# Turning and scaling the attention outputs of seven units behind the last row maximum, with three places for the turned tiles

## The chip, the cores and the metric

The kernel runs on all eight cores of one Trainium2 chip. Each core computes one of eight sequences (1024 tokens of 256 features) with its own copy of the weights; the cores exchange nothing. The metric is the device time of the slowest core in microseconds, as a median over runs.

Five engines work side by side on a core and meet only at semaphores: TensorE (PE) multiplies matrices into the eight banks of PSUM, VectorE (DVE), ScalarE (ACT) and GpSimd (POOL) work elementwise, SyncE (SP) starts transfers. Each engine takes its own instructions strictly in the order in which the program lists them, so an instruction that waits holds up all that stand behind it on that engine.

## The reference

Four blocks follow each other, each with a residual: linear attention with a feed-forward part, a small expanding network, a softmax attention with 16 heads, and eight experts. The change lies in the softmax attention and in what joins it to the experts:

```python
q = (x @ Wq + bq).reshape(B, S, H, Dh)
latent = x @ Wl + bl
k = (latent @ Wk + bk).reshape(B, S, H, Dh)
v = (latent @ Wv + bv).reshape(B, S, H, Dh)
scores = jnp.einsum('bihd,bjhd->bhij', q, k) * SCALE
attn = jax.nn.softmax(scores, axis=-1)
out = jnp.einsum('bhij,bjhd->bihd', attn, v).reshape(B, S, D)
out = out @ Wo + bo                     # x = x + out, then
h = jax.nn.silu(gate) * up              # eight experts, weighted by a router
e_out = jnp.einsum('beti,eid->betd', h, Wd)
```

## The kernel before

The softmax attention is cut into 8 units: unit u holds 4 of the 16 heads (group u // 2) and one half of the 512-token columns of queries (`ib` = u % 2, so even units are the first half of the tokens, odd ones the second). Two streams of tiles run through it.

**Row tiles.** A softmax needs the largest score of each query. TensorE computes the scores with queries on the partitions (`row_tile`, L1232), 32 tiles of 128x512 per unit, 256 in all, into a ring of four banks; VectorE reduces each to a column of maxima (`row_max_of`, L1652), and a row tile may start only when the reduction four tiles earlier is done. After the 32nd tile of a unit VectorE folds the maxima in three short instructions (`unit_maxima`, L1670 to L1675).

**Column tiles.** TensorE computes the scores again with keys on the partitions, the maximum already subtracted in the product (`column_tile`, L1294), into a ring of three banks; ScalarE takes the exponential (L1000); TensorE multiplies the values by it (`values`, L1306), where a column of ones beside the values yields the sum of the exponentials. Four column tiles make a burst, 8 bursts a unit, 64 bursts (0 to 63) in all. The list of TensorE's work is written by hand: in burst n four column tiles alternate with four row tiles, then come the values of burst n - 1. Row tiles run 50 + 4n ahead, so burst 52 holds the last two. From burst 53 on column tiles use two banks more.

ScalarE does three more things on the way: it copies the maxima of the next unit (`maxima_to_rows`, L970, in the seventh burst of a unit), copies the finished output of a unit from its one bank to `oT` (`out_of_unit`, L981, behind the first burst of the next unit), and rounds a down-projection weight of an expert to half precision (`hi_part`, L828, once per unit); GpSimd subtracts to get the low part of it (`lo_parts`, L683).

**Turning and scaling.** `oT` holds outputs with features on the partitions and one sum per head. For each unit VectorE turns the 32x32 blocks (`invert_sums`: transpose L1683 into `turned`, then a reciprocal L1686 of the sums), `scale_outputs` multiplies by the reciprocal and splits into a high and a low half-precision part (L547, L550, L552), and VectorE turns the parts back (`turn_back`, L1694). There is one place for all of it, `turned` and `turned_parts` in `r2`. For units 0 to 5 `scale_outputs` is GpSimd's, for units 6 and 7 VectorE's. A table puts these steps between the row maxima:

```python
INVERT_AFTER, SPREAD_AFTER = 2 * MAX_TILES + 20, 6      # MAX_TILES = 32 row tiles per unit
inverses = [(INVERT_AFTER + MAX_TILES * u + lag, make, u) for u in range(UNITS - 1)
            for lag, make in ((0, invert_sums), (SPREAD_AFTER, turn_back))]
```

So the turn of unit u stands behind row maximum 84 + 32u and its turn back six later; those of units 0 to 5 fall among the 256 row maxima, that of unit 6 behind them.

**The joint to the experts.** In bursts 58 and 59 TensorE projects the outputs of the first half of the tokens (`out_attention`, L1316), 16 products each; burst 58 waits for `att1_done`, the count of turned-back units. VectorE adds the residual and takes the statistics (`residual3`), normalizes (L1449) for TensorE's transposes in burst 62. Unit 7 is turned after that, and everything of the second half of the tokens and the experts follows.

## Time and profile before

| | us |
|---|---|
| median of 3 runs | 497.62 (496.95 to 498.49) |
| profiled execution, its own time | 498.37 |
| its span on the slowest core, core 6 | 496.6 |
| spans of the eight cores | 490.6 to 496.6 |

The profile is of one execution, on core 6. A span runs from the first to the last instruction of a core; 1.8 us of the execution's own time lie outside it. The attention with softmax takes from about 152 to 356 us of the span. "Busy" says how long an engine had an instruction under way; since an instruction may start before the one ahead of it has ended, durations overlap by some hundredths, and the pace of an engine is best read from the starts of successive rows.

### The profile page before, as it was taken

The page shows a single profiled execution, that of the slowest core. Times are in us where ns is not written, and L with a number is a line of the kernel's source. Part 1 is how long each engine was busy: PE and PEld are TensorE (multiplying, and loading weights), DVE is VectorE, ACT ScalarE, POOL GpSimd, SP SyncE. Part 2 cuts the span into 40 slices and gives each one's busy share as a digit, 9 for nine tenths or more (in the row PEclk, how much of TensorE's full clock was granted, in tenths as well). Part 3 has the DMA queues.
Part 4 walks back from the last instruction along what each step waited for, and adds up shares of the span by engine and source line. Part 5 has one row for each costly group of instructions (what it writes and reads, how often), then busy time and mean ns, then how long its engine had stood idle before and what let it go on. Part 6 is the DMA issues. An engine that isn't in the chain of part 4 may idle for free.

```text
span 496.6 us, 6925 instructions; the slowest of 8 cores (490.6 to 496.6 us)
## 1 busy us (share of the span) xinstructions
PE 428.7 (86%) x2588; PEld 199.1 (40%) x2588; DVE 346.0 (70%) x678; ACT 264.9 (53%) x470; POOL 153.0 (31%) x153
## 2 busy tenths in 40 slices
PE   1698699696687879988889889899889999999997
PEld 1357447274342211212222222123344665566656
DVE  5854839637785998999999999944473873444435
ACT  2665271733643116888888988897724323222240
POOL 2999439951322000020210202110032223222330
PEclk9999889978577756999999999999997999999999
DMA  7993000001001341000000000000000000000002
GB/s 207 273 268 65 1 1 1 0 1 42 1 12 35 76 98 37 24 1 24 0 24 24 1 22 1 24 2 2 1 0 1 1 0 1 0 3 1 0 1 84
DMA packets 16595, 16.92 MB, mean 34 GB/s; under 512 B 2865, under 2 KB 15026, under 8 KB 16562
## 3 DMA queue, kind: packets, MB, share of 16 engines
q1 hardware_dynamic: 16394, 16.37, 12.2%
q8 instruction: 20, 0.33, 0.3%
q10 hardware_dynamic: 168, 0.11, 0.1%
q14 instruction: 13, 0.11, 0.1%
HBM read 12.16 MB, written 1.05 MB: 27 GB/s over the span
## 4 chain that ended last, share of the span: by engine, by line
DVE 39%; PE 36%; ACT 7%; POOL 5%; DMA 5%; SPq 4%; issue 3%; ACTq 0%; DVEq 0%; POOLq 0%
DVE row_max L1652 26%; PE bank L1058 25%; DMA q_stack<-in_L_ffn_Wu_dram 4%; ACT r L1000 3%; SPq L561 3%; DVE r L1449 2%; PE bank L1306 2%; DVE r L1570 2%; PE bank L1294 2%; PE bank L1232 1%; PE bank L1072 1%; PE bank L1316 1%; POOL k_stack L763 1%; POOL rstd L723 1%; POOL x_tok L758 1%
## 5 line engine op out<-in xcount | busy, mean ns | idle before, releaser
L1652 DVE TENSOR_REDUCE row_max<-bank 128x1 f32<-128x512 f32 x256 | 154.5, 677 | 3.8 <-PE bank L1232 3.8
L1000 ACT ACTIVATE r<-bank 128x512 f32<-128x512 f32 x256 | 131.3, 606 | 22.2 <-PE bank L1294 22.1
L1232 PE MATMUL bank<-k_stack,q_stack 64*128 64x512 f16 x256 | 91.8, 422 | 8.2 <-DVE row_max L1652 4.8
L1294 PE MATMUL bank<-q_stack,k_stack 64*128 64x512 f16 x256 | 76.5, 390 | 13.4 <-ACT r L1000 6.6
L1306 PE MATMUL bank<-r 128*32 128x512 f32 x512 | 69.1, 612 | 2.3 <-ACT r L1000 1.3
L819 POOL TENSOR_TENSOR r<-r 128x512 f16<-128x512 f32 x32 | 37.5, 1173 | 79.8 <-ACT r L1020 79.8
L1013 ACT ACTIVATE r<-bank 128x512 f32<-128x512 f32 x32 | 19.0, 597 | 77.3 <-PE bank L1058 77.3
L1724 DVE TENSOR_TENSOR r<-r,bank 128x512 f32<-128x512 f32 x32 | 21.8, 685 | 46.5 <-PE bank L1058 45.3
L1294 PEld LDWEIGHTS bank<-q_stack,k_stack 64*128 64x128 f16 x256 | 18.2, 94 | 85.1 <-ACT r L1000 67.1
L1058 PE MATMUL bank<-xT,wg_hi 128*128 128x512 f16 x128 | 44.2, 387 | 1.0 <-DVE xT L1469 0.7
L1058 PE MATMUL bank<-xT,wu_hi 128*128 128x512 f16 x128 | 43.9, 384 | 0.0
L1058 PE MATMUL bank<-wd_hi,r 128*128 128x256 f16 x256 | 42.3, 273 | 0.0
L1072 PE MATMUL bank<-ident,r 128*128 128x128 f32 x72 | 15.2, 382 | 29.8 <-DVE r L1449 29.8
L1232 PEld LDWEIGHTS bank<-k_stack,q_stack 64*128 64x128 f16 x256 | 20.5, 95 | 42.7 <-DVE row_max L1652 31.6
L1058 PE MATMUL bank<-wd_lo,r 128*128 128x256 f16 x128 | 34.9, 273 | 0.0
L1820 DVE SCALAR_TENSOR_TENSOR r<-bank,route,r 128x256 f32<-128x256 f32 x56 | 24.5, 479 | 12.9 <-PE bank L1058 12.9
L547 POOL TENSOR_TENSOR r<-r,sums_inv 128x256 f32<-128x256 f32 x6 | 3.7, 619 | 87.5 <-DVE sums_inv L1686 87.5
L1058 PEld LDWEIGHTS bank<-wd_hi,r 128*128 128x128 f16 x256 | 25.1, 98 | 4.3
L1072 PEld LDWEIGHTS bank<-ident,r 128*128 128x128 f32 x72 | 12.2, 197 | 33.9 <-DVE r L1449 18.8
L1058 PE MATMUL bank<-xT,wg_lo 128*128 128x512 f16 x64 | 24.8, 387 | 0.0
L720 POOL TENSOR_TENSOR var_eps<-mv,eps 128x4 f32<-128x4 f32 x8 | 1.6, 198 | 74.6 <-DVE mv L1437 74.6
L1058 PE MATMUL bank<-xT,wu_lo 128*128 128x512 f16 x64 | 24.5, 383 | 0.0
(224 smaller groups left out, 708.5 us busy)
## 6 DMA issues: line engine op xcount, KB each, us to landing
k_stack<-in_L_ffn_Wg_dram SPq DMA_DIRECT2D x1, 2048.0 KB, 12.4
q_stack<-in_L_ffn_Wu_dram SPq DMA_DIRECT2D x1, 2048.0 KB, 19.7
q_stack<-r SPq DMA_DIRECT2D x18, 64.0 KB, 2.3
k_stack<-r SPq DMA_DIRECT2D x18, 64.0 KB, 2.2
x_tok<-in_L_attn_x_dram SPq DMA_DIRECT2D x4, 256.0 KB, 4.5
wd_hi<-in_L_attn_w_dram SPq DMA_DIRECT2D x1, 1024.0 KB, 10.7
wd_lo<-in_L_attn_w_dram SPq DMA_DIRECT2D x1, 1024.0 KB, 14.1
r<-in_L_ffn_Wd_dram SPq DMA_DIRECT2D x4, 256.0 KB, 2.8
```

The lines of the kernel that those rows point to most:

```text
L561: sp.dma_start(dst, src).then_inc(split.loaded, 16)
L819: pool.tensor_tensor(h_moe[1][:, of % 2, m, at], silu[:, j % 4, :], h_moe[0][:, of % 2, m, at], ALU.subtract).then_inc(hmoe_lo_done, 1)
L1000: act.activation(probs[:, tile % P_SLOTS, :], col_bank((exp_done, tile + 1))[:], ACT.Exp, scale=SCALE).then_inc(exp_done, 1)
L1013: act.activation(silu[:, j % 4, :], bank[4 + 2 * (j % 2)][:], ACT.Silu).then_inc(silu_done, 1)
L1058: last = pe.matmul(out_ap, stationary[0](ps, c), moving(pm, c), start=(k == 0), stop=(k == len(terms) - 1))
L1072: last = pe.transpose(bank[T_BANK[n] + KC * i + c][:, t * P:(t + 1) * P], (n_tok[:, HT * i + t] if normed is None else normed[:, t]) [:, c ...
L1232: pe.matmul(bank[row_bank_of(n)][:], qs[rows, g, hh % PH, it * P:(it + 1) * P], ks[rows, g, hh % PH, jb * NB:(jb + 1) * NB], start=True, s ...
L1294: pe.matmul(col_bank((exp_done, tile + 1))[:], ks[rows, g, hh % PH, jt * P:(jt + 1) * P], qs[rows, g, hh % PH, ib * NB:(ib + 1) * NB], sta ...
L1306: last = pe.matmul(bank[OUT_BANK][32 * hh:32 * hh + 32, :], v_aug[:, jt, GH * g + hh, :], probs[:, (n * GH + hh) % P_SLOTS, :], start=(jt ...
L1652: dve.tensor_reduce(row_max[:, u % 2, it, hh, jb:jb + 1], bank[row_bank_of(n)][:], AX_X, ALU.max)\
L1724: dve.tensor_tensor(silu[:, j % 4, :], silu[:, j % 4, :], bank[5 + 2 * (j % 2)][:], ALU.mult).then_inc(hmoe_done, 1)
L1820: dve.scalar_tensor_tensor(out=moe_acc[:, t, :], in0=bank[t // 2][:, (t % 2) * D:(t % 2 + 1) * D], scalar=route_w[:, t, e:e + 1], in1=(moe ...
```

## The change

All steps of turning and scaling of units 0 to 6 leave the row maxima and stand behind the last of them, in the order of units 0, 2, 4, 1, 6, 3, 5; unit 7 stays where it was. `turned`, `turned_parts` and `sums_inv` get three places in turn, so that the next unit can be turned while GpSimd still scales the last. GpSimd scales units 0 to 6 (before: 0 to 5), and does so after all eight low parts of the experts' weights. Burst 58 waits for five turned units (0, 2, 4, 1, 6) instead of seven. The turning back of units 3 and 5 stands around `residual3(0)`.

```diff
-INVERT_AFTER, SPREAD_AFTER = 2 * MAX_TILES + 20, 6
+TURN_ORDER = (0, 2, 4, 1, 6, 3, 5, 7)
+TURN_PLACES = 3
+EVEN_TURNED = 1 + TURN_ORDER.index(6)
...
-        turned = view(r2, 1024, NB, "p (b c) -> p b c", c=BLOCK)
+        turned_at = [view(r2, at, NB, "p (b c) -> p b c", c=BLOCK) for at in (1024, 2048, 2560)]
...
-            for e in range(2):
-                lo_parts(split_d[e])
-            for u in range(UNITS):
-                if u < UNITS - 2:
-                    scale_outputs(pool, u)
-                if u + 2 < EXPERTS:
-                    lo_parts(split_d[u + 2])
+            for split in split_d:
+                lo_parts(split)
+            for k in range(UNITS - 1):
+                scale_outputs(pool, k)
...
-                        pe.wait_ge(att1_done, UNITS - 1)
+                        pe.wait_ge(att1_done, EVEN_TURNED)
...
-            def invert_sums(u):
+            def invert_sums(k):
+                u, place = TURN_ORDER[k], k % TURN_PLACES
                 g, ib = divmod(u, IB)
                 dve.wait_ge(o_done, u + 1)
...
-                if u >= UNITS - 2:
+                if k == UNITS - 1:
...
-                for at, make, unit in inverses:
-                    if n == at:
-                        make(unit)
-            for at, make, unit in inverses:
-                if at >= UNITS * MAX_TILES:
-                    make(unit)
+            invert_sums(0)
+            for k in range(1, UNITS - 2):
+                invert_sums(k)
+                turn_back(k - 1)
...
-            for tp in range(2):
-                residual3(tp)
+            invert_sums(UNITS - 2)
+            turn_back(UNITS - 3)
+            residual3(0)
+            turn_back(UNITS - 2)
+            residual3(1)
```

VectorE in one unit of row maxima, before (L1652 is a row maximum, `r<-r` the turning and the turning back):

```order
L1652 TENSOR_REDUCE row_max<-bank 128x1 [waits m16_done,rows_full]
L1652 TENSOR_REDUCE row_max<-bank 128x1 [waits rows_full] x20
L1683 STREAM_TRANSPOSE r<-r 128x512 [waits o_done]
L1686 RECIPROCAL sums_inv<-r 128x16 [waits o_turned]
L1652 TENSOR_REDUCE row_max<-bank 128x1 [waits rows_full] x6
L1694 STREAM_TRANSPOSE r<-r 128x512 [waits o_lo_done]
L1652 TENSOR_REDUCE row_max<-bank 128x1 [waits rows_full] x5
L1670 TENSOR_REDUCE head_max<-row_max 128x16 [waits mT_full,rows_max_done]
```

The same unit on VectorE after the change (lines are one higher):

```order
L1653 TENSOR_REDUCE row_max<-bank 128x1 [waits m16_done,rows_full]
L1653 TENSOR_REDUCE row_max<-bank 128x1 [waits rows_full] x31
L1671 TENSOR_REDUCE head_max<-row_max 128x16 [waits mT_full,rows_max_done]
L1673 TENSOR_SCALAR m<-head_max 128x16 [waits max_step]
L1676 SCALAR_TENSOR_TENSOR m<-head_max,m 128x16 [waits max_step]
```

Two transposes and a reciprocal have left each of the six units from the third on; nothing else in them moved.

VectorE behind the last row maximum, before, up to the second residual:

```order
L1675 SCALAR_TENSOR_TENSOR m<-head_max,m 128x16
L1683 STREAM_TRANSPOSE r<-r 128x512
L1686 RECIPROCAL sums_inv<-r 128x16
L547 TENSOR_TENSOR r<-r,sums_inv 128x16x16
L550 CAST r<-r 128x16x16
L552 TENSOR_TENSOR r<-r 128x16x16
L1694 STREAM_TRANSPOSE r<-r 128x512
L1715 TENSOR_TENSOR x_tok<-bank,x_tok 128x512
L1430 BN_STATS bn<-x_tok 128x6 x2
L1715 TENSOR_TENSOR x_tok<-bank,x_tok 128x512
```

The same place after the change. The piece begins with the turn of unit 3; ahead of it stand the turn of unit 0, and four times the turn of the next unit (2, 4, 1, 6) with the turning back of the one before it:

```order
L1685 STREAM_TRANSPOSE r<-r 128x512
L1688 RECIPROCAL sums_inv<-r 128x16
L1696 STREAM_TRANSPOSE r<-r 128x512
L1685 STREAM_TRANSPOSE r<-r 128x512
L1688 RECIPROCAL sums_inv<-r 128x16
L1696 STREAM_TRANSPOSE r<-r 128x512
L1713 TENSOR_TENSOR x_tok<-bank,x_tok 128x512
L1431 BN_STATS bn<-x_tok 128x6 x2
L1696 STREAM_TRANSPOSE r<-r 128x512
L1713 TENSOR_TENSOR x_tok<-bank,x_tok 128x512
```

Seven turns and seven turns back stand there instead of one of each, and VectorE's own three scaling instructions of unit 6 are gone to GpSimd.

## Rows read from the trace of the kernel before

**Rows 1.** The page: its header, and the shares of the chain by line.

```profile
span 496.6 us, 6925 instructions; the slowest of 8 cores (490.6 to 496.6 us)
...
DVE row_max L1652 26%; PE bank L1058 25%; DMA q_stack<-in_L_ffn_Wu_dram 4%; ACT r L1000 3%; SPq L561 3%; DVE r L1449 2%; PE bank L1306 2%; DVE r L1570 2%; PE bank L1294 2%; PE bank L1232 1%; PE bank L1072 1%; PE bank L1316 1%; POOL k_stack L763 1%; POOL rstd L723 1%; POOL x_tok L758 1%
```

**Rows 2.** Chain that ended last, around burst 50: start us, us, what.

```profile
307.62 11.46 DVE row_max L1652 x19
...
319.08 0.39 PE bank L1294
```

**Rows 3.** DVE in order of time, one unit: start, us, line, out<-in, count.

```profile
214.07 0.70 DVE L1683 STREAM_TRANSPOSE r<-r 128x512 f32<-128x512 f32 x1
214.81 0.25 DVE L1686 RECIPROCAL sums_inv<-r 128x16 f32<-128x16 f32 x1
214.98 3.61 DVE L1652 TENSOR_REDUCE row_max<-bank 128x1 f32<-128x512 f32 x6
218.50 0.70 DVE L1694 STREAM_TRANSPOSE r<-r 128x512 f16<-128x512 f16 x1
219.13 3.04 DVE L1652 TENSOR_REDUCE row_max<-bank 128x1 f32<-128x512 f32 x5
...
222.73 12.64 DVE L1652 TENSOR_REDUCE row_max<-bank 128x1 f32<-128x512 f32 x21
```

**Rows 4.** ACT in order of time, 196 to 238 us; [idle before <-releaser].

```profile
197.24 2.06 ACT L1000 ACTIVATE r<-bank 128x512 f32<-128x512 f32 x4 [0.33 <-PE bank L1294]
...
212.33 2.06 ACT L1000 ACTIVATE r<-bank 128x512 f32<-128x512 f32 x4
214.72 2.06 ACT L1000 ACTIVATE r<-bank 128x512 f32<-128x512 f32 x4 [0.33 <-PE bank L1294]
217.40 2.06 ACT L1000 ACTIVATE r<-bank 128x512 f32<-128x512 f32 x4 [0.62 <-PE bank L1294]
...
235.93 2.06 ACT L1000 ACTIVATE r<-bank 128x512 f32<-128x512 f32 x4 [0.33 <-PE bank L1294]
```

**Rows 5.** All engines in order of time, burst 7, where nothing is turned.

```profile
206.91 0.39 PE L1294 MATMUL bank<-q_stack,k_stack 64*128 64x512 f16 x1
...
207.34 2.06 ACT L1000 ACTIVATE r<-bank 128x512 f32<-128x512 f32 x4 [0.37 <-PE bank L1294]
...
207.99 0.39 PE L1294 MATMUL bank<-q_stack,k_stack 64*128 64x512 f16 x1 [0.25 <-ACT r L1000]
...
208.31 1.07 PE L1306 MATMUL bank<-r 128*32 128x512 f32 x8
...
209.31 0.39 PE L1294 MATMUL bank<-q_stack,k_stack 64*128 64x512 f16 x1
```

**Rows 6.** DVE in order of time behind the last row maximum.

```profile
328.74 0.18 DVE L1675 SCALAR_TENSOR_TENSOR m<-head_max,m 128x16 f16<-128x16 f32 x1
337.08 0.71 DVE L1683 STREAM_TRANSPOSE r<-r 128x512 f32<-128x512 f32 x1 [8.16 <-ACT r L981]
...
338.12 0.42 DVE L547 TENSOR_TENSOR r<-r,sums_inv 128x256 f32<-128x256 f32 x1
...
339.37 0.71 DVE L1694 STREAM_TRANSPOSE r<-r 128x512 f16<-128x512 f16 x1
342.20 0.69 DVE L1715 TENSOR_TENSOR x_tok<-bank,x_tok 128x512 f32<-128x512 f32 x1 [2.12 <-PE bank L1316]
```

**Rows 7.** PE in order of time, the first projection in burst 58.

```profile
340.18 0.27 PE L1316 MATMUL bank<-wo_hi,r 128*128 128x256 f16 x1
```

**Rows 8.** POOL in order of time: scaling of unit 0, last low part.

```profile
215.14 0.62 POOL L547 TENSOR_TENSOR r<-r,sums_inv 128x256 f32<-128x256 f32 x1 [11.70 <-DVE sums_inv L1686]
...
216.30 0.67 POOL L552 TENSOR_TENSOR r<-r 128x256 f16<-128x256 f32 x1
...
326.16 1.15 POOL L683 TENSOR_TENSOR wd_lo<-route,wd_hi 128x512 f16<-128x512 f32 x1 [3.08 <-ACT wd_hi L828]
```

**Rows 9.** Busy time by stretch of core 6, with PEclk, the granted TensorE clock.

```profile
367.00:380.00 13.00, 10.03 (x37) 4.60 (x35) 6.88 (x9) 3.53 (x7) 5.70 (x6) 0.74 0.00 0
```

More of the change, by code:

```diff
@@ L227, in build @@
         latT = [r2[0:LATENT + 1, 512 * k:512 * (k + 1)].bitcast(F16) for k in range(2)]
-        turned = view(r2, 1024, NB, "p (b c) -> p b c", c=BLOCK)
-        turned_parts = r2[:, 0:NB // 2].bitcast(F16).rearrange("p (b c) -> p b c", c=BLOCK)
+        turned_at = [view(r2, at, NB, "p (b c) -> p b c", c=BLOCK) for at in (1024, 2048, 2560)]
+        turned_parts_at = [r2[:, NB // 2 * k:NB // 2 * (k + 1)].bitcast(F16).rearrange("p (b c) -> p b c", c=BLOCK)
+                           for k in range(TURN_PLACES)]
         n_router = xT_both[:].bitcast(F32).rearrange("p a c (i w) -> p (a c) i w", i=IB)[:, :, 1, :]
@@ L248, in build @@
                  for k in range(2)]
-        sums_inv = sb("sums_inv", [P, NB // BLOCK])
+        sums_inv_at = sb("sums_inv", [P, TURN_PLACES, NB // BLOCK])
         wait_cell = sb("wait_cell", [P, 4])
@@ L541, in weigh_sums, with scale_outputs @@
                .then_inc(att0_done[t % 2], 1)
-        def scale_outputs(eng, u):
-            scaled, hi, lo = turned[:, :, 0:DH], turned_parts[:, :, 0:DH], turned_parts[:, :, DH:BLOCK]
-            eng.wait_ge(sums_inverted, u + 1)
-            eng.tensor_tensor(scaled, scaled, sums_inv[:].unsqueeze(2).to_broadcast([P, NB // BLOCK, DH]), ALU.mult)\
-                .then_inc(o_scaled, 1)
-            eng.wait_ge(o_scaled, u + 1)
+        def scale_outputs(eng, k):
+            turned, parts = turned_at[k % TURN_PLACES], turned_parts_at[k % TURN_PLACES]
+            scaled, hi, lo = turned[:, :, 0:DH], parts[:, :, 0:DH], parts[:, :, DH:BLOCK]
+            eng.wait_ge(sums_inverted, k + 1)
+            eng.tensor_tensor(scaled, scaled, sums_inv_at[:, k % TURN_PLACES].unsqueeze(2)
+                              .to_broadcast([P, NB // BLOCK, DH]), ALU.mult).then_inc(o_scaled, 1)
+            eng.wait_ge(o_scaled, k + 1)
             eng.tensor_copy(hi, scaled).then_inc(o_hi_done, 1)
-            eng.wait_ge(o_hi_done, u + 1)
+            eng.wait_ge(o_hi_done, k + 1)
             eng.tensor_tensor(lo, scaled, hi, ALU.subtract).then_inc(o_lo_done, 1)
@@ L1677, in unit_maxima, with turn_back @@
                    .then_inc(m16_done, 1)
-            def invert_sums(u):
+            def invert_sums(k):
+                u, place = TURN_ORDER[k], k % TURN_PLACES
                 g, ib = divmod(u, IB)
                 dve.wait_ge(o_done, u + 1)
-                dve.transpose(turned.rearrange("p b c -> p (b c)"), oT[:, g, ib * NB:(ib + 1) * NB])\
+                dve.transpose(turned_at[place].rearrange("p b c -> p (b c)"), oT[:, g, ib * NB:(ib + 1) * NB])\
                     .then_inc(o_turned, 1)
-                dve.wait_ge(o_turned, u + 1)
-                dve.reciprocal(sums_inv[:], turned[:, :, DH]).then_inc(sums_inverted, 1)
-                if u >= UNITS - 2:
-                    scale_outputs(dve, u)
-            def turn_back(u):
-                g, ib = divmod(u, IB)
-                dve.wait_ge(o_lo_done, u + 1)
-                dve.transpose(o_parts(g, ib), turned_parts.rearrange("p b c -> p (b c)")).then_inc(att1_done, 1)
-            inverses = [(INVERT_AFTER + MAX_TILES * u + lag, make, u) for u in range(UNITS - 1)
-                        for lag, make in ((0, invert_sums), (SPREAD_AFTER, turn_back))]
+                dve.wait_ge(o_turned, k + 1)
+                dve.reciprocal(sums_inv_at[:, place], turned_at[place][:, :, DH]).then_inc(sums_inverted, 1)
+                if k == UNITS - 1:
+                    scale_outputs(dve, k)
+            def turn_back(k):
+                g, ib = divmod(TURN_ORDER[k], IB)
+                dve.wait_ge(o_lo_done, k + 1)
+                dve.transpose(o_parts(g, ib), turned_parts_at[k % TURN_PLACES].rearrange("p b c -> p (b c)"))\
+                    .then_inc(att1_done, 1)
             for n in range(EARLY_ROWS[2], UNITS * MAX_TILES):
-                u, r = divmod(n, MAX_TILES)
                 row_max_of(n)
-                if r == MAX_TILES - 1:
-                    unit_maxima(u)
-                for at, make, unit in inverses:
-                    if n == at:
-                        make(unit)
-            for at, make, unit in inverses:
-                if at >= UNITS * MAX_TILES:
-                    make(unit)
+                if n % MAX_TILES == MAX_TILES - 1:
+                    unit_maxima(n // MAX_TILES)
+            invert_sums(0)
+            for k in range(1, UNITS - 2):
+                invert_sums(k)
+                turn_back(k - 1)
             def residual3(tp):
```

## The prediction, written before the changed kernel ran

> **What bounds the kernel now.** I read the chain of work that ended last first, because it says on which engine's pace the time hangs. Its largest share is VectorE's row maxima, 26% [rows 1]; it lies on them through the whole attention and leaves VectorE for TensorE at 319.08 us, shortly before the last of them [rows 2]. VectorE in order of time then shows what it does per unit: row maxima back to back at 0.60 us (21 in 12.64 us), and among them a turn and a turning back [rows 3]. None of those rows has an idle time in brackets. So VectorE sets the pace of this stretch, and each thing taken from it there is a candidate for a gain.
>
> The question is what paces the stretch once VectorE has less to do, so I read the second loop, in a burst where nothing is turned [rows 5]. The first column tile starts at 206.91, its exponential at 207.34 (0.43 later). The fourth column tile must wait for that exponential, since the ring has three banks: 207.99, with ScalarE as its releaser. 0.32 later, at 208.31, come the values, and at 209.31 the next burst begins. TensorE and ScalarE together need 2.40 us per burst with no wait for VectorE in it; VectorE's four row maxima need 4 x 0.60 = 2.39 to 2.40. The two loops are equally long. ScalarE in order of time says the same: with only VectorE's plain work beside it a burst follows the last after 2.39 us (212.33 to 214.72) [rows 4].
>
> That decides the size of the gain. The second loop also has extras per unit: the copy of a unit's output, the copy of the maxima and the weight rounding. Today they hide behind VectorE's turns; afterwards they will not.
>
> **The change, part by part.**
>
> *Turns leave the row maxima.* On VectorE a turn takes 214.98 - 214.07 = 0.91 us of its slots and a turning back 219.13 - 218.50 = 0.63 [rows 3], 1.54 per unit. The six row maxima between them take 3.52 us, 0.07 less than six at 0.60, so some 1.47 is what VectorE would gain per unit. This is the upper bound. The lower and likelier value comes from ScalarE's bursts. With turns a unit takes 235.93 - 214.72 = 21.21 us (eight bursts from the third of one unit to the third of the next). The stretch 197.24 to 214.72 is seven bursts without any turn and holds each of the three extras once: 17.48 us. One plain burst more, 2.39, gives 19.87 us for a unit without turns [rows 4]. Saved per unit: 21.21 - 19.87 = 1.34. I take this one, since it is the real pair of loops measured and not one engine alone; it differs from VectorE's bound by 0.13, which is what the extras take back.
>
> *How many units.* The first turn stands in burst 9 or so, at 214.07; the bursts from 214.72 on come in five full periods until burst 50: 5 x 1.34 = 6.70. Of the sixth pair of turns only the first delay reaches the others, as in the burst from 214.72 to 217.40, 2.68 instead of 2.39: 0.29 [rows 4]. Its turning back stands where hardly a row tile is left to be held up, and the chain has left VectorE by then [rows 2]. Sum 7.0 us off the time at which burst 58 comes. VectorE itself is done a further 0.6 us earlier with respect to the bursts, for it also drops that last turning back.
>
> *Turns behind the last row maximum.* I count in times of the trace before. VectorE is free at 328.92 [rows 6], now at about 328.3. It then waits 8.16 us today for unit 6's output, which ScalarE copies at 337.05; in this hole the turns of units 0, 2, 4 and 1 must fit. Each needs 0.99 us of turn and reciprocal (214.07 to 215.06), then on GpSimd from 215.14 to 216.97, 1.83 us [rows 3, 8], and with 0.08 for a handover 1.91. With three places the turn of the next unit overlaps GpSimd's work, so GpSimd is the pace: 328.3 + 1.07 + 4 x 1.91 = 337.0. GpSimd's last low part ends at 326.16 + 1.15 = 327.3 [rows 8], ahead of the first scaling, which begins at 329.4; its other seven still follow ScalarE's rounding, as now. Unit 6 can be scaled from 337.08 + 1.06 = 338.1 on, so the queue is empty with 1.1 us to spare, and these four units cost nothing. If the hole were gone they would cost all their 7.6 us.
>
> *Unit 6 on GpSimd.* It is on the path to burst 58. Today VectorE scales from 338.12 until the turning back at 339.37, 1.25 us with the handovers, and that starts and takes 0.71, to 340.08; TensorE projects from 340.18 [rows 6, 7]. Now the scaling is 1.83 + 0.08 from 338.14: turning back 340.06 to 340.77, projection at 340.87. **Cost 0.69 us**, on the path, since TensorE starts 0.10 after the turning back ends, so it is that which it waits for. The Trainium skill (GPSIMD Engine Reference, Engine selection) speaks against just this step: it gives two-input elementwise work to VectorE, as GpSimd would be about twice as slow; by that, 2 x 1.25 = 2.5 us, the cost would be about 1.3 us and the time 0.6 us longer than mine. The rows, 0.62 against 0.42 for the same multiply, decide for 0.69 [rows 6, 8].
>
> *Units 3 and 5.* Their turns stand between and are needed only by the second half of the tokens, long after. The turn of unit 3 (0.91) runs while GpSimd scales unit 6. Unit 5's turning back comes after GpSimd is done with unit 3 and then unit 5 is scaled: VectorE is free for the first residual at 341.98 + 0.71 = 342.7, and the projection delivers at 342.20 + 0.69 = 342.9 [rows 6]. Just hidden; the last turning back (0.7) falls into the wait for the second projection, which comes only after another burst and 16 products. I price these at nothing, with up to 0.3 at risk.
>
> *Three places* cost memory only. The lower wait (five instead of seven) costs nothing and is what lets units 3 and 5 come late.
>
> **Sum.** 7.0 - 0.7 = 6.3 us off. Profiled execution 498.37 - 6.3 = 492.1. The median of the runs is 0.75 lower, 497.62, and gives **491.3 us**.
>
> **The rivals.**
>
> *VectorE alone is the pace* (the second loop gives way more than the one stretch shows): 5 x 1.47 + 0.29 - 0.69 = 7.0 off, 490.6. Against it: the loop of [rows 5] has no slack.
>
> *GpSimd slows beside the transposes.* Its 1.83 us was measured beside row maxima, which read PSUM; now the transposes read and write the same SBUF. At 2.4 us a pass four end at 328.3 + 1.07 + 4 x 2.48 = 339.3 instead of 337.0, unit 6 follows until 341.8 and is 2.5 late instead of 0.7: 4.5 off, 493.1. The Trainium skill (GPSIMD Engine Reference, Specifications) has GpSimd share its SBUF interfaces with VectorE, with contention for VectorE instructions in a two-port mode or with two SBUF inputs; the transposes have one input, which speaks against this case, and no row here shows the pair.
>
> *Slower than before, by the same queue.* TensorE stands in burst 58 until five units have gone through GpSimd one by one. It decides once that wait eats 7.0 us: fifth turning back done at 347.1, so 328.3 + 1.07 + 5(x + 0.08) + 0.71 = 347.1, x = 3.3 us a pass. At 3.6 us the time would be 1.5 us longer than before, 499.1. Nothing in the trace comes near: the pass from 215.14 took 1.83 [rows 8].
>
> *The turns were not the pace.* If bursts took 2.65 us on average anyway, only the 0.7 would be left: 498.3. Against it: the bursts from 197.24 to 214.72 take 2.50 on average with all extras [rows 4].
>
> *The clock.* Core 6 had 0.74 of the granted clock from 367 to 380 us [rows 9], all else in the experts' part at the full one. The stretch moves in time. If it fell away, up to 0.26 x 13 = 3.4 us would go; if it doubled, as much would come. I give this no sign, but it widens the range.
>
> **How the numbers follow.** Forecast 0.75 (own range 490.2 to 492.6); VectorE alone 0.10; GpSimd slowed 0.08; not the pace 0.04; slower by the queue 0.03. The measurement can tell 0.3%, 1.5 us, from no change. The first three are all faster by more: 0.93; "not the pace" is within it, 0.04; slower 0.03. Range: the GpSimd case bounds it above at 493.1; below, VectorE alone with half the clock's 3.4 gives 488.9, of which I take most: 489.4.
>
> **What the profile after would show.** No L1685 among the row maxima; VectorE's maxima from one fold of a unit to the next without a gap above 0.2 us; ScalarE's bursts 19.9 us per unit, with waits for VectorE gone from TensorE. Behind them seven turns, GpSimd passes of 1.83 us end to end, the fourth over before unit 6's copy; TensorE's first projection 6.3 us earlier than 340.18, at about 333.9, if core 6's start of the attention is the same. Wrong I would be if a unit took 20.5 us or more (then another wait paces the bursts), if GpSimd's passes grew past 2 us, or if the experts' part changed its length by over 1.5 us, which would be the clock.

## The result, and the profile after

The changed kernel takes **491.98 us** (median of 9 runs, 490.26 to 495.24), the kernel before 497.62 (median of 9 runs, 495.69 to 500.82). The ratio of the two is 0.988, with a 95% interval of 0.9846 to 0.9915: 6.0 us off by the ratio, 5.6 by the medians. Forecast were 491.3 us and 6.3 off, within 489.4 to 493.1. The profiled execution took 492.37 us, its span 490.6 on core 4. The ratios here, and the ratios and medians below, leave out executions in which one die's clock was disturbed.

The page's header, the granted clock in 40 slices, and the shares of the chain, which answer to [rows 1]:

```profile
span 490.6 us, 6925 instructions; the slowest of 8 cores (484.9 to 490.6 us)
...
PEclk9998979979558755999999999999999999999999
...
DVE row_max L1653 26%; PE bank L1059 25%; DMA q_stack<-in_L_ffn_Wu_dram 4%; ACT r L1001 4%; SPq L565 3%; DVE r L1450 2%; PE bank L1307 2%; DVE r L1571 2%; PE bank L1295 1%; PE bank L1233 1%; PE bank L1317 1%; POOL k_stack L767 1%; PE bank L1073 1%; POOL rstd L727 1%; POOL x_tok L762 1%
```

The shares of the chain are those of before. VectorE's row maxima still hold 26%, although they have lost 7 us of delay, and ScalarE has one percent more. The shares agree with two loops of nearly one length: work was taken out of one, and the chain was not handed over to the other. They do not show it by themselves; experiments 5 and 6 do.

VectorE in order of time, one unit from fold to fold; it answers to [rows 3]:

```profile
204.38 19.31 DVE L1653 TENSOR_REDUCE row_max<-bank 128x1 f32<-128x512 f32 x32
223.72 0.19 DVE L1671 TENSOR_REDUCE head_max<-row_max 128x16 f32<-128x32 f32 x1
...
224.25 19.31 DVE L1653 TENSOR_REDUCE row_max<-bank 128x1 f32<-128x512 f32 x32
```

No turn stands between the maxima. From 204.38 to 224.25 a unit takes 19.87 us, of which the maxima take 19.31 without an idle time in brackets. Brackets show only waits of more than 0.15 us, and taken one by one the 32 maxima hold a shorter one. Their starts are 0.60 us apart, but once in a unit, from 216.94 to 217.61, the step is 0.67, because the row tile came late. So VectorE's own work fills about 19.8 of the 19.87 us. ScalarE in the same stretch, as in [rows 4]; the last field is the idle time ahead and what ended it:

```profile
217.57 2.06 ACT L1001 ACTIVATE r<-bank 128x512 f32<-128x512 f32 x4 [0.33 <-PE bank L1295]
219.97 2.06 ACT L1001 ACTIVATE r<-bank 128x512 f32<-128x512 f32 x4 [0.33 <-PE bank L1295]
221.89 0.65 ACT L829 ACTIVATE wd_hi<-r 128x512 f16<-128x512 f32 x1
222.41 2.09 ACT L1001 ACTIVATE r<-bank 128x512 f32<-128x512 f32 x4
...
237.45 2.06 ACT L1001 ACTIVATE r<-bank 128x512 f32<-128x512 f32 x4 [0.33 <-PE bank L1295]
```

217.57 to 237.45 is 19.88 for eight bursts; before it was 21.21 [rows 4]. A plain burst follows the last after 2.40. The burst of 222.41 shows how an extra is absorbed: the rounding of 221.89 falls into the time in which ScalarE would have waited, and the burst comes 2.44 after the one at 219.97. Of the 0.52 between 221.89 and 222.41 only 0.04 is seen.

What TensorE waits for, between 200 and 300 us, by form of instruction (count | busy, mean ns | idle before, releasers), and then the engines' waits from 205 to 305 us (us in total, times, longest):

```profile
L1295 PE MATMUL bank<-q_stack,k_stack 64*128 64x512 f16 x163 | 50.0, 382 | 10.6 <-ACT r L1001 5.3 <-DVE row_max L1653 3.6
```

```profile
PEld bank L1295 <- ACT r L1001: 53.2, 71, 0.9
...
PE bank L1295 <- DVE row_max L1653: 3.9, 10, 0.5
...
PEld bank L1233 <- DVE row_max L1653: 1.6, 6, 0.3
```

The waits of TensorE's column and row tiles for VectorE are few, 3.9 + 1.6 us in 100 us, but they have not gone. In the 100 us of before from 215 on the same view has 12.9 + 2.6 + 1.8 us of them.

VectorE behind the last row maximum, answering to [rows 6]. The piece begins with the first turn:

```profile
323.61 0.70 DVE L1685 STREAM_TRANSPOSE r<-r 128x512 f32<-128x512 f32 x1
...
326.55 0.71 DVE L1696 STREAM_TRANSPOSE r<-r 128x512 f16<-128x512 f16 x1 [1.08 <-POOL r L556]
...
332.91 0.71 DVE L1685 STREAM_TRANSPOSE r<-r 128x512 f32<-128x512 f32 x1 [2.08 <-ACT r L982]
...
335.86 0.71 DVE L1696 STREAM_TRANSPOSE r<-r 128x512 f16<-128x512 f16 x1 [0.50 <-POOL r L556]
...
337.64 0.71 DVE L1696 STREAM_TRANSPOSE r<-r 128x512 f16<-128x512 f16 x1 [0.19 <-POOL r L556]
338.69 0.69 DVE L1713 TENSOR_TENSOR x_tok<-bank,x_tok 128x512 f32<-128x512 f32 x1 [0.33 <-PE bank L1317]
...
342.00 0.69 DVE L1713 TENSOR_TENSOR x_tok<-bank,x_tok 128x512 f32<-128x512 f32 x1 [1.23 <-PE bank L1317]
```

GpSimd in the same stretch, answering to [rows 8]: its last low part, the first two scalings, the fourth one and the last instruction of its pass, and unit 6's:

```profile
321.99 1.15 POOL L687 TENSOR_TENSOR wd_lo<-route,wd_hi 128x512 f16<-128x512 f32 x1 [18.71 <-ACT wd_hi L829]
324.69 0.62 POOL L551 TENSOR_TENSOR r<-r,sums_inv 128x256 f32<-128x256 f32 x1 [1.54 <-DVE sums_inv L1688]
...
326.47 0.62 POOL L551 TENSOR_TENSOR r<-r,sums_inv 128x256 f32<-128x256 f32 x1
...
330.04 0.62 POOL L551 TENSOR_TENSOR r<-r,sums_inv 128x256 f32<-128x256 f32 x1
...
331.20 0.67 POOL L556 TENSOR_TENSOR r<-r 128x256 f16<-128x256 f32 x1
333.99 0.62 POOL L551 TENSOR_TENSOR r<-r,sums_inv 128x256 f32<-128x256 f32 x1 [2.12 <-DVE sums_inv L1688]
```

The four passes from 324.69 to 330.04 follow each other after 1.78 or 1.79 us, with no idle time between. The queue of four is empty at 331.87, and unit 6's scaling can start only at 333.99: 2.12 us to spare. TensorE's first projection, answering to [rows 7]:

```profile
336.67 0.27 PE L1317 MATMUL bank<-wo_hi,r 128*128 128x256 f16 x1 [0.77 <-issue]
```

**Where the time went.** The slowest core is another one now (4, before 6), so I split both spans by ScalarE's exponentials, in us:

| stretch | before, core 6 | after, core 4 |
|---|---|---|
| start to burst 2 | 194.8 | 197.7 |
| bursts 2 to 10 | 19.87 | 19.87 |
| bursts 10 to 58 | 124.15 | 117.12 |
| bursts 58 to 59 | 3.58 | 4.24 |
| bursts 59 to 63 | 10.13 | 10.13 |
| burst 63 to the end | 144.07 | 141.59 |

The three rows from burst 10 to burst 63 hold the change: -7.03, +0.66 and nothing, so **6.4 us off**. Each of the three is within 0.04 of this on all eight cores of its trace. The first and the last row are not the change: within the one trace of after, burst 2 comes between 189.8 and 197.7 us, and the last stretch takes 141.6 to 144.7; in the trace of before they lie between 189.9 and 194.8 and between 141.7 and 144.6. The last one goes with the clock: it takes 141.6 to 141.7 us on the three cores that have a granted clock of 1.00 all through it (5 before, 4 and 6 after), and 142.5 to 144.7 on the other thirteen. By stretches, first core 7 and then core 4 (length, busy PE, PEld, DVE, ACT, POOL, then PEclk, DMA share, GB/s):

```profile
361.00:368.00 7.00, 6.20 (x19) 3.03 (x20) 2.08 (x4) 2.31 (x4) 0.28 (x1) 0.51 0.00 0
```

```profile
361.00:368.00 7.00, 5.33 (x26) 2.24 (x23) 6.21 (x13) 2.23 (x4) 4.53 (x5) 1.00 0.00 0
```

Core 7 had TensorE at about 1.2 GHz there (0.51) and took 144.1 us from burst 63 on, core 4 kept 2.4 GHz (1.00) and took 141.6. These 2.5 us come and go from core to core, in both kernels.

### The profile page after: what moved, and what is told of

It is laid out like the page before. It is cut to its first block, busy times and chain, and to the rows that moved or that the text cites. A ratio compares the mean times of both kernels' runs of the same rounds, so it can differ in the third digit from the quotient of the medians.

```text
span 490.6 us, 6925 instructions; the slowest of 8 cores (484.9 to 490.6 us)
## 1 busy us (share of the span) xinstructions
PE 420.1 (86%) x2588; PEld 197.7 (40%) x2588; DVE 345.9 (71%) x675; ACT 264.7 (54%) x470; POOL 154.6 (32%) x156
## 4 chain that ended last, share of the span: by engine, by line
DVE 37%; PE 35%; ACT 7%; DMA 6%; POOL 5%; SPq 4%; issue 4%; ACTq 0%; DVEq 0%; POOLq 0%
DVE row_max L1653 26%; PE bank L1059 25%; DMA q_stack<-in_L_ffn_Wu_dram 4%; ACT r L1001 4%; SPq L565 3%; DVE r L1450 2%; PE bank L1307 2%; DVE r L1571 2%; PE bank L1295 1%; PE bank L1233 1%; PE bank L1317 1%; POOL k_stack L767 1%; PE bank L1073 1%; POOL rstd L727 1%; POOL x_tok L762 1%
## 5 line engine op out<-in xcount | busy, mean ns | idle before, releaser
L1233 PE MATMUL bank<-k_stack,q_stack 64*128 64x512 f16 x256 | 89.4, 421 | 4.7 <-issue 2.4
L1295 PE MATMUL bank<-q_stack,k_stack 64*128 64x512 f16 x256 | 75.4, 389 | 16.5 <-ACT r L1001 7.2
L687 POOL TENSOR_TENSOR wd_lo<-r,wd_hi 128x512 f16<-128x512 f32 x4 | 4.6, 1156 | 95.5 <-ACT wd_hi L829 95.5
L1821 DVE SCALAR_TENSOR_TENSOR r<-bank,route,r 128x256 f32<-128x256 f32 x56 | 24.5, 480 | 12.9 <-PE bank L1059 12.9
L687 POOL TENSOR_TENSOR wd_lo<-route,wd_hi 128x512 f16<-128x512 f32 x4 | 4.6, 1154 | 63.7 <-ACT wd_hi L829 63.7
```

The costliest lines, as they stand in the source:

```text
L1233: pe.matmul(bank[row_bank_of(n)][:], qs[rows, g, hh % PH, it * P:(it + 1) * P], ks[rows, g, hh % PH, jb * NB:(jb + 1) * NB], start=True, s ...
L1295: pe.matmul(col_bank((exp_done, tile + 1))[:], ks[rows, g, hh % PH, jt * P:(jt + 1) * P], qs[rows, g, hh % PH, ib * NB:(ib + 1) * NB], sta ...
L1821: dve.scalar_tensor_tensor(out=moe_acc[:, t, :], in0=bank[t // 2][:, (t % 2) * D:(t % 2 + 1) * D], scalar=route_w[:, t, e:e + 1], in1=(moe ...
```

## The experiments

Ten kernels ran, in three groups, each beside runs of the kernel before on the same chip. Experiments 1 to 7 and 10 ran on one chip, 8 and 9 on a second. Beside them the kernel before took 499.7 to 500.2 us (medians), not the 497.6 of the first comparison, so the ratios count and not the times. "Unit" is ScalarE's time for eight bursts, from burst 10 on and on cores at full clock, "58 to 59" the time between the first exponentials of these bursts.

| kernel | ratio to before (95%) | unit | 58 to 59 |
|---|---|---|---|
| before | 1 | 21.22 | 3.58 |
| the change | 0.988 (0.9846 to 0.9915) | 19.87 | 4.23 |
| 1 unit 6 on VectorE | 0.9864 (0.9828 to 0.9899) | 19.87 | 3.58 |
| 2 no early turns | 0.9864 (0.9819 to 0.9908) | 19.87 | 3.57 |
| 3 one place | 1.0008 (0.998 to 1.0035) | 19.87 | 10.9 |
| 4 four column banks | 1.0153 (1.0102 to 1.0204) | 20.89 | 4.25 |
| 5 copies, before | 1.0022 (1.0003 to 1.004) | 21.22 | |
| 6 copies, change | 0.9967 (0.9948 to 0.9986) | 20.46 | |
| 7 values earlier | 0.9931 (0.9903 to 0.9958) | 19.99 | 3.75 |
| 8 two places | one execution | 19.87 | 4.23 |
| 9 wait for seven | 1.0007 (0.9967 to 1.0046) | 19.87 | 9.3 to 9.7 |
| 10 GpSimd longer | 1.0106 (1.0071 to 1.0141) | 19.87 | 14.7 to 15.1 |

**Experiment 1: unit 6 scaled by VectorE again.** All else is the change's, but for the places of some turnings back around unit 6's, which move so that VectorE is free for it.

```diff
             for k in range(UNITS - 1):
-                scale_outputs(pool, k)
+                if TURN_ORDER[k] != 6:
+                    scale_outputs(pool, k)
...
-                if k == UNITS - 1:
+                if u >= UNITS - 2:
                     scale_outputs(dve, k)
```

> The changed kernel with unit 6's scaling given back to VectorE; the turning back of unit 1 stands ahead of unit 6's turn, so that nothing is between that turn and its turning back, and the turning back of unit 5 stands behind the statistics of the first four token tiles. My theory, that GpSimd's slower pass on the path to burst 58 costs 0.69 us: TensorE's first projection starts about 0.1 us after its values of burst 57 end, instead of some 0.8 us, and the time is 0.7 us below the changed kernel's (491.98 by its median, so about 491.3; ratio to before near 0.987). Rival, that the projection waits for something else as well (the count of five units as such, or VectorE's longer list): the 0.8 us wait stays, and the time with it.

Measured: 492.87 us, ratio 0.9864. The unit kept its 19.87 (on cores 6 and 7 only from burst 18 on, see the last section), and bursts 58 to 59 fell from 4.23 back to 3.58. VectorE in order of time, from unit 6's turn to its turning back:

```profile
331.21 0.71 DVE L1686 STREAM_TRANSPOSE r<-r 128x512 f32<-128x512 f32 x1 [0.30 <-ACT r L983]
331.96 0.25 DVE L1689 RECIPROCAL sums_inv<-r 128x16 f32<-128x16 f32 x1
332.25 0.43 DVE L551 TENSOR_TENSOR r<-r,sums_inv 128x256 f32<-128x256 f32 x1
332.71 0.29 DVE L554 CAST r<-r 128x256 f16<-128x256 f32 x1
333.03 0.43 DVE L556 TENSOR_TENSOR r<-r 128x256 f16<-128x256 f32 x1
333.49 0.71 DVE L1697 STREAM_TRANSPOSE r<-r 128x512 f16<-128x512 f16 x1
```

Turn to turning back is 333.49 - 331.21 = 2.28 us here, and 335.86 - 332.91 = 2.95 in the change: 0.67. So moving this one pass to GpSimd costs 0.66 and buys nothing. By the trace this version is 0.66 us ahead of the change, the best of all that compute everything; the intervals of the two ratios cannot tell them apart.

**Experiment 2: the turns left out.** The kernel before, in which units 0 to 5 are neither turned nor scaled at all (this part of the computation is missing, and the projection reads the tiles of the last group for all groups); unit 6 stays. The counts that the engines wait for are lowered to fit.

```diff
-                if u < UNITS - 2:
-                    scale_outputs(pool, u)
...
-                    last = pe.matmul(bank[tp][:, t * D:(t + 1) * D], o_parts(g, ib)[:, at:at + P], wo1[part][:, g, :],
+                    last = pe.matmul(bank[tp][:, t * D:(t + 1) * D], o_parts(3, ib)[:, at:at + P], wo1[part][:, g, :],
...
-            inverses = [(INVERT_AFTER + MAX_TILES * u + lag, make, u) for u in range(UNITS - 1)
+            inverses = [(INVERT_AFTER + MAX_TILES * u + lag, make, u) for u in range(UNITS - 2, UNITS - 1)
```

> The kernel before with the turning and scaling of units 0 to 5 left out altogether; the projection then reads the outputs of unit 6 or 7 in place of those of all groups, so the computation is changed there. This is the gain of the change alone, without the work behind the last row maximum. My theory (two loops of equal length): a unit of eight bursts takes 19.87 us instead of 21.21, burst 58 comes 7.0 us earlier, VectorE scales unit 6 as before, so 497.62 - 7.0 = 490.6. Rival, VectorE alone is the pace: a unit takes 19.74, 7.5 us or more. Rival, another wait paces the bursts: 20.5 us or more per unit.

Measured: 493.88 us, ratio 0.9864, the unit at 19.87, bursts 58 to 59 at 3.57. Work that is left out gains no more than work moved behind the last row maximum (experiment 1): from burst 10 to burst 63 the two agree within 0.02 us, so in the hole the turns of four units, and behind it those of two, are free.

**Experiment 3: one place.** Each unit's turning back must be over before the next is turned; so the first residual, too, moves ahead of the turn of unit 5 (not in the lines shown).

```diff
-TURN_PLACES = 3
+TURN_PLACES = 1
...
-            invert_sums(0)
-            for k in range(1, UNITS - 2):
+            for k in range(UNITS - 2):
                 invert_sums(k)
-                turn_back(k - 1)
+                turn_back(k)
```

> The changed kernel with one place for the turned tiles instead of three: each unit is turned, scaled by GpSimd and turned back before the next is turned. My theory: a unit then takes 0.99 + 1.91 + 0.71, 3.6 us, and the four units ahead of unit 6 need 14.5 us, while its output is there 8.9 us behind the last row maximum; unit 6 follows until 18.1. TensorE's wait in burst 58 grows from 0.8 to about 6.3 us, and of the gain of 5.6 to 6.3 us next to nothing is left: 497.5, ratio near 1.00. Rival, that the hole behind the row maxima is wide enough anyway: no longer than the changed kernel, 492.

Measured: ratio 1.0008, the gain is gone. The unit is still 19.87; all that the trace shows as lost lies behind the last row maximum. VectorE on core 7:

```profile
326.94 0.71 DVE L1696 STREAM_TRANSPOSE r<-r 128x512 f16<-128x512 f16 x1 [1.94 <-POOL r L556]
...
330.47 0.71 DVE L1696 STREAM_TRANSPOSE r<-r 128x512 f16<-128x512 f16 x1 [1.94 <-POOL r L556]
...
341.06 0.71 DVE L1696 STREAM_TRANSPOSE r<-r 128x512 f16<-128x512 f16 x1 [1.93 <-POOL r L556]
```

A unit takes 3.53 us instead of 1.79, since turn, pass and turning back follow each other, and VectorE stands 1.94 us of each. The fifth is turned back at 341.77. Bursts 58 to 59 take 10.9 us, 6.7 more than in the change, while TensorE's wait grew only from 0.77 to 5.57 us, by 4.8. The rest is in the projection itself, whose products run at another speed. TensorE on core 7, and the stretch's granted clock:

```profile
341.88 0.37 PE L1317 MATMUL bank<-wo_hi,r 128*128 128x256 f16 x1 [5.57 <-issue]
...
345.03 0.42 PE L1317 MATMUL bank<-wo_lo,r 128*128 128x256 f16 x1
```

```profile
340.00:342.00 2.00, 0.12 (x1) 0.14 (x2) 0.94 (x2) 0.00 (x0) 0.95 (x2) 0.50 0.00 0
342.00:344.00 2.00, 2.00 (x11) 1.36 (x10) 0.62 (x2) 0.00 (x0) 1.12 (x3) 0.50 0.00 0
```

During the wait the granted clock fell to 0.50, 1.2 GHz, and stayed there through the 16 products: 341.88 to 345.03 is 15 steps of 0.21 us, where after has 336.67 to 338.30, 15 of 0.11, so 16 x 0.10 = 1.6 to 1.7 us more. 4.8 + 1.7 is within 0.2 of the 6.7. Bursts 59 to 63 take another 0.7 more, 10.9 instead of 10.13. The Trainium skill (TensorE: Matmul & The Clock Gate, Part 1) has the half rate as the level to which an idle TensorE falls back; by that rule a long stall before dense work is paid twice, and the trace agrees, 0.50 against 1.00.

**Experiment 4: four column banks.** The disputed second loop, given a fourth bank for the column tiles, which the row tiles lose.

```diff
-ROW_BANK, COL_BANK, OUT_BANK = (0, 1, 4, 5), (2, 3, 7), 6
+ROW_BANK, COL_BANK, OUT_BANK = (0, 1, 4), (2, 3, 7, 5), 6
...
-LATE_BURST, LATE_COL_BANK = 53, (4, 5)
+LATE_BURST, LATE_COL_BANK = 53, (4,)
```

> The changed kernel with four banks for column tiles and three for row tiles, instead of three and four. My theory is that the wait of the fourth column tile for the first exponential makes TensorE's and ScalarE's loop 2.40 us a burst. With four banks this wait is gone, so the extras of ScalarE can be caught up and a unit falls from 19.87 to VectorE's own 19.75 us: up to 0.8 us less in all, 491.2. Rival: with three banks VectorE runs out of row tiles while TensorE is in the values of a burst (1.0 us, with at most 1.7 row maxima in it): VectorE shows idle time in every burst, a unit takes over 20.2 us and the time is over 494.

Measured: ratio 1.0153, slower than before. The unit is 20.89 on six cores; on two, whose granted clock was 0.81 until 270 us, it was 22.95 for that time. VectorE in order of time on core 0:

```profile
211.31 16.41 DVE L1653 TENSOR_REDUCE row_max<-bank 128x1 f32<-128x512 f32 x26 [0.24 <-PE bank L1233]
...
232.20 8.25 DVE L1653 TENSOR_REDUCE row_max<-bank 128x1 f32<-128x512 f32 x13 [0.24 <-PE bank L1233]
```

A row maximum comes every 16.41 / 26 = 0.63 us on average, where the change has 19.31 / 32 = 0.60: with three banks a row tile waits for the maximum of the tile three before it, and this wait lies on TensorE, where the column tiles queue behind it. In 100 us from 205 on TensorE's row tiles wait 26.9 + 5.8 us for VectorE here, and 1.6 in the change. The rival held. It doesn't free the second loop and test it; it shows that the row side needs its four banks, each of which VectorE empties in 0.60.

The unit alone does not make this kernel slower than before, since 20.89 is still under 21.22, and bursts 10 to 58 take 122.1 us, 2.1 less than before. It loses ahead of them. Burst 2 comes at 197.7 to 201.5 us here and at 189.1 to 195.9 in experiment 1 on the same chip; on core 0 the eleventh row maximum starts 13.6 us behind the first here and 9.5 there. On the two cores with the clock of 0.81, which are the slowest of the profiled execution, another 4.4 us come in bursts 10 to 58. What holds the first row maxima was not examined.

**Experiments 5 and 6: the same load on ScalarE, before and after.** Two copies (L1011, 1.17 us together) in each unit's third burst, in the kernel before and in the change.

```diff
+                if r == 2 and 0 < u < UNITS - 1:
...
+                    for half in range(2):
+                        act.activation(spare[:, half], wkv0[0][:, half], ACT.Copy).then_inc(spare_done, 1)
```

> The kernel before with two more copies of 128x512 on ScalarE behind the third burst of each of units 1 to 6 (some 0.96 us of its time, nothing reads them). My theory, that under the turns VectorE is the only pace and the other loop has slack: ScalarE's idle time of 0.62 us in the next burst takes most of it, the rest goes into VectorE's waiting rows; a unit stays at 21.2 to 21.4 us and the time within 1 us of before. Rival, that TensorE's and ScalarE's loop is the pace in the kernel before too: the unit grows by 0.34 us or more, 2 us and more in all.

> The changed kernel with the same two copies per unit. My theory, that without the turns the extras of ScalarE are no longer hidden: of 0.96 us only the 0.33 of idle time in the next burst is covered, so a unit grows by 0.6, from 19.87 to 20.5 us, 3.8 us in all over six units, and the ratio to before rises from 0.988 to about 0.996. Rival, that VectorE alone is the pace there: nothing or nearly nothing, under 0.15 us per unit.

Measured: the kernel before takes 21.22 per unit without the copies and with them, and 0.29 more in all from burst 10 to 58, which comes behind burst 50; ratio 1.0022. In the change the unit goes from 19.87 to 20.46, bursts 10 to 58 from 117.12 to 120.64; ratio 0.9967. So 0.59 per unit where VectorE carries no turns, nothing where it does. ScalarE of the change with copies, and then VectorE later in the same unit, core 2:

```profile
218.36 2.06 ACT L1003 ACTIVATE r<-bank 128x512 f32<-128x512 f32 x4 [0.33 <-PE bank L1302]
220.29 1.17 ACT L1011 ACTIVATE spare<-wkv_hi 128x512 f16<-128x512 f16 x2
221.32 2.08 ACT L1003 ACTIVATE r<-bank 128x512 f32<-128x512 f32 x4
```

```profile
223.78 1.29 DVE L1660 TENSOR_REDUCE row_max<-bank 128x1 f32<-128x512 f32 x2 [0.50 <-PE bank L1240]
```

From 218.36 to 221.32 is 2.96, not 2.40. The copies begin at 220.29, 1.93 after the four exponentials; of a plain burst 0.47 is left, and the copies hold ScalarE until 221.32, 1.03. So 0.56 stays. VectorE, which had no wait in brackets in a unit of the change, now stands 0.50 us for a row tile of TensorE. This is the pair that shows the second loop at work: the turns of before covered it, and after the change it is bare.

**Experiment 7: the values earlier.** Experiment 1's kernel, in which a burst's values stand ahead of its fourth column tile.

```diff
+                    if n and hh == GH - 1:
+                        values(n - 1)
                     column_tile(n, hh)
...
-                if n:
-                    values(n - 1)
```

> The kernel of the first experiment (unit 6's scaling on VectorE), and in each burst the values of the burst before stand ahead of the fourth column tile instead of behind the last row tile. My theory: the fourth column tile needs the first exponential, about 1.03 us behind the first column tile, and the values' 1.0 us now lie in that wait; TensorE's and ScalarE's loop falls from 2.40 to about 2.1 us a burst, ScalarE catches up its extras, and VectorE's row maxima alone are the pace: a unit takes 19.75 us instead of 19.87, 0.7 us less in all, and with the first experiment's 0.66 about 490.6 (ratio 0.985). Rival, that the gap of 1.0 us now in the row tiles starves VectorE: idle time in its row maxima and a unit of more than 19.87.

Measured: ratio 0.9931, slower than experiment 1; the unit 19.99 instead of 19.87. My theory fell. TensorE on core 0:

```profile
226.81 0.39 PE L1296 MATMUL bank<-q_stack,k_stack 64*128 64x512 f16 x1 [0.26 <-ACT r L1002]
226.81 0.39 PE L1234 MATMUL bank<-k_stack,q_stack 64*128 64x512 f16 x1
227.13 1.06 PE L1308 MATMUL bank<-r 128*32 128x512 f32 x8
```

After the values three column tiles find free banks, and the fourth waits 0.26 for an exponential, as the one at 207.99 did before [rows 5]. The order only turns the loop by one tile: three banks are three banks, wherever the values stand. Bursts 10 to 58 took 1.5 us more and 59 to 63 0.8; on cores 2 and 3, whose granted clock was 0.81 until 270 us, bursts 10 to 58 took another 5.4.

**Experiment 8: two places.** `TURN_PLACES = 2`, nothing else.

> The changed kernel with two places for the turned tiles instead of three. My theory: when unit k + 1 is turned, unit k - 1 has been turned back and only unit k is at GpSimd, so the third place is never needed: GpSimd's passes stand end to end as with three, TensorE's wait in burst 58 is the same 0.8 us (exponentials of burst 59 start 4.23 us behind those of burst 58) and the time that of the changed kernel. Rival, that a third place takes up some lateness: gaps between GpSimd's passes and a longer wait.

Measured in one execution, so without a ratio: span 493.5, unit 19.87, bursts 58 to 59 4.23. The four passes in the hole began at 324.77, 326.56, 328.34 and 330.13 on core 4: the spacing of 1.79 is that of three places. By this trace the third place buys nothing; one less than two costs everything (experiment 3).

**Experiment 9: wait for seven.** Burst 58 waits for seven units again, and the turns of 3 and 5 stand ahead of the first residual.

```diff
-EVEN_TURNED = 1 + TURN_ORDER.index(6)
+EVEN_TURNED = UNITS - 1
...
-            residual3(0)
             turn_back(UNITS - 2)
+            residual3(0)
```

> The changed kernel with burst 58 waiting for seven turned units instead of five; the turning back of units 3 and 5 stands ahead of the first residual. This undoes the lower wait alone. My theory: two more passes of GpSimd, 1.79 us each as the trace after shows, come before the projection: the exponentials of burst 59 start 4.23 + 3.6 = 7.8 us behind those of burst 58, and the ratio to before rises from 0.988 to about 0.995. Rival, that units 3 and 5 are through in time anyway: 4.3 us and 0.988.

Measured: ratio 1.0007, so no gain is left that can be told from none, where 0.995 was expected. VectorE's turning back of the last of the seven on core 3, and the first residual:

```profile
339.06 0.71 DVE L1696 STREAM_TRANSPOSE r<-r 128x512 f16<-128x512 f16 x1 [1.07 <-POOL r L556]
343.55 0.69 DVE L1713 TENSOR_TENSOR x_tok<-bank,x_tok 128x512 f32<-128x512 f32 x1 [3.78 <-PE bank L1317]
```

TensorE waits 4.33 us, 3.6 more than in the change, as two passes of 1.79 say. Then the projection runs at a granted clock of 0.50 like that of experiment 3, and takes 1.7 us more; bursts 58 to 59 are 5.1 to 5.5 longer than in the change, and 59 to 63 up to 0.7. The lowered wait is therefore as much a part of the gain as the moved turns.

**Experiment 10: GpSimd longer.** Two subtractions on GpSimd, whose result nothing reads, ahead of each pass of the change.

```diff
             for k in range(UNITS - 1):
...
+                for half in range(2):
+                    pool.tensor_tensor(spare[:, half], wkv0[0][:, 0], wkv0[0][:, 1], ALU.subtract)
                 scale_outputs(pool, k)
```

> The changed kernel with two idle subtractions of 128x512 on GpSimd ahead of each of its seven scaling passes, 2.3 us more a pass by the rows of the low parts. This is the rival of my prediction by which the queue through GpSimd makes the kernel slower than before, forced. By its sum: a pass takes 4.1 us, five of them with the turn and the turning back 22.9 us behind the last row maximum instead of 13.0, so TensorE's wait in burst 58 grows by some 9.9 us and the time comes out above before: about 501.9, ratio 1.009. If the hole behind the row maxima were wider than I think: less, down to 492.

Measured: ratio 1.0106, slower than before. On core 2 bursts 58 to 59 took 14.85, 10.6 more than in the change. VectorE's first two turnings back on core 2, and TensorE's first projection:

```profile
326.95 0.71 DVE L1704 STREAM_TRANSPOSE r<-r 128x512 f16<-128x512 f16 x1 [3.31 <-POOL r L558]
...
330.96 0.71 DVE L1704 STREAM_TRANSPOSE r<-r 128x512 f16<-128x512 f16 x1 [2.42 <-POOL r L558]
```

```profile
343.78 0.37 PE L1325 MATMUL bank<-wo_hi,r 128*128 128x256 f16 x1 [9.71 <-issue]
```

A pass takes 4.01 us. TensorE stands 9.71 us, 8.9 more than in the change, and its products then come every 0.21 us: 8.9 + 1.7 = 10.6. This is the rival "slower, by the same queue", made real.

## Why the prediction held, point by point, and where it didn't

**The pace per unit** (term 7.0). Forecast: 19.87 us a unit and 7.0 off until burst 58. Measured: 19.87 on all eight cores from burst 10 on, and 7.03. Of this 6.73 to 6.76 come in the five units up to burst 50 (forecast 6.70) and 0.28 to 0.30 behind them (0.29), so each part holds and not the sum alone. The choice of the lower value, 1.34 per unit and not VectorE's 1.47, is confirmed from three sides: experiment 2 takes the turns out altogether and gets the same 19.87, experiment 6 finds ScalarE's load uncovered, and experiment 7 moves the values and gets stuck on the same ring of banks. The rival "VectorE alone is the pace" was priced at 19.74, but VectorE's own work turned out to be about 19.8. The second loop therefore costs under 0.1 us a unit here; VectorE is still the pace nearly all the time, and the two accounts are 0.1 us a unit apart, less than the ratios can tell.

**What I said would vanish and didn't.** I expected TensorE's waits for VectorE to be gone. 5.5 us of 17.3 are left in 100 us of the attention. The words went too far for two loops of one length: each ends now and then behind the other. The term of the sum did not hang on it.

**The hole** (term 0). Forecast: four units through GpSimd at 1.91 us each, done 1.1 us before unit 6 can be scaled. Measured: 1.79 each and 2.1 us to spare. The term of nothing is right; the spacing was 0.12 too long, because I took a handover of 0.08 behind every pass and they follow each other with none. VectorE was also done 0.5 us earlier, counted from burst 2, than forecast; together this is the 1.0 us more to spare. The rival of a GpSimd slowed beside the transposes is out: its multiply takes 0.62 us and its subtraction 0.67 there, as beside the row maxima of before [rows 8].

**Unit 6 on GpSimd** (term 0.69). Measured 0.66 in the trace, and given back by experiment 1. The Trainium skill's advice to keep two-input elementwise work on VectorE (GPSIMD Engine Reference, Engine selection) holds in its direction; an estimate by its factor of about two gave a cost of 1.3 us. The trace has 0.62 against 0.43 for the multiply and 0.67 against 0.43 for the subtraction, so 1.4 to 1.6.

**Units 3 and 5** (term 0, 0.3 at risk). The first residual waits 0.33 us for the projection, the second 1.23, so VectorE is ready ahead of both. The cover is thin for the first: 0.33 us, where the forecast had 0.2. The forecast names unit 5 for the turning back ahead of the first residual; it is unit 3's, and unit 5's is the one behind it.

**Three places** ("cost memory only"). True, but two do as well; I had not asked how many are needed.

**The size of the whole.** 6.3 forecast, 6.4 in the bursts of the trace, 6.0 by the ratio, whose interval reaches from 4.2 to 7.7 us. TensorE's first projection stood 340.18 - 194.8 = 145.4 us behind burst 2 before and stands 336.67 - 197.7 = 139.0 behind it now: 6.4 earlier. The median came out 0.7 above the forecast, which is less than what the first and the last stretch scatter by from core to core, and I call no cause for it.

**The rival on the other side.** I priced its break-even at 3.3 us a pass and 0.08 between them, from the length of the queue alone. Experiment 10 bears on it: at 4.01 from pass to pass the bursts lose 10.6 and have 6.4 to lose, so they are 4.2 behind the kernel before, where the forecast's sum gives 3.0. Over five passes 4.2 is 0.84 each, so break-even is by estimate at 3.2 us from pass to pass, not 3.4. The difference is the step that the sum left out: a long stand of TensorE also halves its clock for the projection behind it, 1.7 us, or 0.34 a pass, of which the queue's earlier start gave some back. Experiments 3 and 9 show the same: there no gain could be seen any more with a stand only 4.8 and 3.6 us longer than the change's, against 6.4 to lose.

## What to carry to other kernels

Before taking load from the busiest engine, measure the loop next to it in a stretch where the load is absent; that stretch, not the load's own length, gives the gain (1.34 here, not 1.54 per unit). Off-path work can be moved into a hole if the queue of its slowest stage is counted to the end: passes times pace against the moment that the last one is needed; two places make it overlap, and one place, or a wait for units that nobody needs yet, left no gain that could be measured. The one pass on the path stays on the faster engine, even where all its sisters go to the slower one.

## What the runs showed of the hardware that I had not expected

- Stalls of TensorE of 4.3, 5.6 and 9.7 us (experiments 9, 3 and 10) took its granted clock to 0.50, and the 16 products behind them ran at 0.21 us each instead of 0.11. In the change the stand before the same products is 0.77 us, and the clock stayed at 1.00.
- On the chip of experiments 1 to 7, two cores at a time stood at a granted clock of 0.81 for part of the attention, with the others of their die at 1.00: cores 6 and 7 in experiments 1 and 4, cores 2 and 3 in experiment 7. A unit took 21.6 to 23.2 us under it, and TensorE was busy nearly without a break. In experiment 4, cores 7 and 0:

```profile
235.00:270.00 35.00, 34.52 (x206) 7.48 (x200) 31.04 (x53) 27.08 (x53) 1.15 (x1) 0.81 0.06 17
```

```profile
235.00:270.00 35.00, 32.69 (x224) 7.80 (x221) 34.16 (x60) 30.68 (x61) 2.31 (x2) 1.00 0.06 16
```

Core 7 did 53 row maxima in these 35 us and core 0 60. No experiment was made on what sets this.
- GpSimd and VectorE's transposes, both on SBUF, did not slow each other: 0.62 us for the multiply and 0.67 for the subtraction [rows 8], beside row maxima as beside transposes, and 0.65 to 0.71 for a transpose.
